# One transpose instead of two for the FFN input, with the split into high and low part moved behind it

## The diff under test

The normalised tokens `ln_tok` are transposed once, as fp32, 8 transposes for a chunk in place of 16 in fp32r. Each half of the channels is then taken out of PSUM by ScalarE, rounding to the high part, and by VectorE, subtracting that high part from the same bank. `hidden` waits half by half, and only with its first block of hidden units; its three products stand in another order, so that the low part of the input enters last. The tiles `lnt_hi`, `lnt_lo` and `ident_r` go, and with them `high`, `low` and `channels`.

```diff
@@ ScalarE
-            def high(f, b):
-                c = THIRDS * f + b
-                act.wait_ge(s5_ln, c + 1)
-                if not isinstance(c, int) or c >= 1:
-                    act.wait_ge(s5_tr, 2 * c - 1)
-                act.activation(lnt_hi[:, :, :], ln_tok[:, :, :], ACT.Copy).then_inc(s5_lnhi, 1)
-
-            def channels_low(f, b):
-                c = THIRDS * f + b
-                act.wait_ge(s5_tr, 2 * (c + 1))
-                act.activation(ln_lo[b][:, :, :], ps[:, 6:8, :], ACT.Copy).then_inc(s5_chlo, 1)
+            def channels_high(f, b):
+                c = THIRDS * f + b
+                for h in range(HALVES):
+                    act.wait_ge(s5_tr, HALVES * c + h + 1)
+                    act.activation(ln_hi[b][:, h, :], ps[:, h, :], ACT.Copy).then_inc(s5_chhi, 1)
...
-            high(0, 0)
-            channels_low(0, 0)
-            high(0, 1)
+            channels_high(0, 0)
             gelu(0, 0)
-            channels_low(0, 1)
+            channels_high(0, 1)
@@ VectorE
-            def low(f, b):
-                dve.wait_ge(s5_lnhi, THIRDS * f + b + 1)
-                dve.tensor_tensor(lnt_lo[:, :, :], ln_tok[:, :, :], lnt_hi[:, :, :].bitcast(f32), ALU.subtract).then_inc(s5_lnlo, 1)
...
-            def channels(f, b):
+            def channels_low(f, b):
                 c = THIRDS * f + b
-                dve.wait_ge(s5_tr, 2 * c + 1)
-                dve.tensor_copy(ln_hi[b][:, :, :], ps[:, 0:2, :]).then_inc(s5_chhi, 1)
+                for h in range(HALVES):
+                    dve.wait_ge(s5_chhi, HALVES * c + h + 1)
+                    dve.tensor_tensor(ln_lo[b][:, h, :], ps[:, h, :], ln_hi[b][:, h, :].bitcast(f32), ALU.subtract).then_inc(s5_chlo, 1)
@@ TensorE
             def transpose5(f, b):
                 c = THIRDS * f + b
-                for part_, src, ready, used, bank in ((0, lnt_hi, s5_lnhi, s5_chhi, 0), (1, lnt_lo, s5_lnlo, s5_chlo, 6)):
-                    pe.wait_ge(ready, c + 1)
+                pe.wait_ge(s5_ln, c + 1)
+                for h in range(HALVES):
                     if not isinstance(c, int) or c >= 1:
-                        pe.wait_ge(used, c)
-                    for h in range(HALVES):
-                        for j in range(TPC):
-                            ins = pe.transpose(ps[:, bank + h, j * P:(j + 1) * P].bitcast(f32r), src[:, j, h * P:(h + 1) * P], ident_r[:, :])
+                        pe.wait_ge(s5_chlo, HALVES * (c - 1) + h + 1)
+                    for j in range(TPC):
+                        ins = pe.transpose(ps[:, h, j * P:(j + 1) * P], ln_tok[:, j, h * P:(h + 1) * P], ident)
                     ins.then_inc(s5_tr, 1)
 
             def hidden(f, b):
                 c = THIRDS * f + b
-                pe.wait_ge(s5_chhi, c + 1)
-                pe.wait_ge(s5_chlo, c + 1)
                 for t in range(HT):
...
-                    products = [(w, x, h) for h in range(HALVES) for w, x in ((w1_hi, ln_hi), (w1_hi, ln_lo), (w1_lo, ln_hi))]
+                    products = [(w, x, h) for h in range(HALVES) for w, x in ((w1_hi, ln_hi), (w1_lo, ln_hi), (w1_hi, ln_lo))]
                     for i, (w, x, h) in enumerate(products):
+                        if t == 0 and i % 3 == 0:
+                            pe.wait_ge(s5_chhi, HALVES * c + h + 1)
+                        if t == 0 and x is ln_lo:
+                            pe.wait_ge(s5_chlo, HALVES * c + h + 1)
                         ins = pe.matmul(o, w[:, h, ws], x[b][:, h, :], start=i == 0, stop=i == len(products) - 1)
```

More of the change, by code:

```diff
@@ L173, in layer_kernel @@
         ln_tok = sb("ln_tok", [P, TPC, C])
-        lnt_hi, lnt_lo = (sb(f"lnt_{x}", [P, TPC, C], f32r) for x in ("hi", "lo"))
-        ident_r = sb("ident_r", [P, P], f32r)
         ln_hi = [sb(f"ln_hi{b}", [P, HALVES, CHUNK], f32r) for b in range(THIRDS)]
@@ L331, in layer_kernel @@
         s5_base = sem("s5_base")
-        ident_in = sem("ident_in")
-        s5_lnhi = sem("s5_lnhi")
-        s5_lnlo = sem("s5_lnlo")
         s5_tr = sem("s5_tr")
@@ L650, in stage5 @@
                 if two:
-                    high(*earlier(f, b, -2))
-                    channels_low(*earlier(f, b, -2))
+                    channels_high(*earlier(f, b, -2))
             act.wait_ge(s4_idx, 1)
-            high(0, 0)
-            channels_low(0, 0)
-            high(0, 1)
+            channels_high(0, 0)
             gelu(0, 0)
-            channels_low(0, 1)
+            channels_high(0, 1)
             for b in range(THIRDS):
@@ L1117, in stage5 @@
                     rows_in(*later(f, b, 2))
-                    low(*later(f, b, 2))
                 place_idx(f, b, ahead=not isinstance(f, int) or f < FSTEPS - 1)
@@ L1121, in stage5 @@
                 if two:
-                    channels(*later(f, b, 2))
+                    channels_low(*later(f, b, 2))
                     unrouted(*later(f, b, 2))
@@ L1129, in _ @@
             dve.tensor_copy(idx_get[:, :, :].rearrange("p b j -> p (b j)"), idx[:, 0:TPS]).then_inc(s5_idx, 1)
-            dve.tensor_copy(ident_r[:, :], ident).then_inc(ident_in, 1)
             rows_in(0, 0)
-            low(0, 0)
-            channels(0, 0)
+            channels_low(0, 0)
             rows_in(0, 1)
-            low(0, 1)
             unrouted(0, 0)
             splits(0, 0, range(0, 6))
-            channels(0, 1)
+            channels_low(0, 1)
             unrouted(0, 1)
@@ L1349, in stage5 @@
                 second(f, b, 1)
-            pe.wait_ge(ident_in, 1)
             transpose5(0, 0)
```

## The program it belongs to

```python
_, idx = jax.lax.top_k(weights, k)              # k = 4608, then kk = k - 1 are kept
sel = jnp.take_along_axis(x, sel_idx[:, :, None], axis=1)
h = jax.nn.gelu(jnp.einsum('bkd,dh->bkh', sel, w1) + b1)     # d = 256, h = 1024
y = jnp.einsum('bkh,hd->bkd', h, w2) + b2
y = y * w_sel[..., None]
processed = jnp.zeros_like(x).at[batch_idx, sel_idx].set(y)
return processed + x
```

## Where the time went without the edit

| what | value |
|---|---|
| time, median of 3 runs | 629.91 us |
| time of the profiled execution | 628.35 us |
| span of the profiled execution | 626.7 us |
| TensorE matmul busy in the span | 460.1 us, 73% |
| VectorE busy in the span | 453.2 us, 72% |
| ScalarE busy in the span | 262.4 us, 42% |
| chain that ended last: L1326 (`hidden`), L1340 (`second`), L1311 (`transpose5`) | 16%, 16%, 2% of the span |
| gelu of 128x512 by ScalarE, L631, mean of one | 689 ns |
| subtraction of 128x512 by VectorE, L1088, mean of one | 692 ns |
| matmul records of stage 5, first to last | 386.5 to 607 us |

### Profiler output for the unedited kernel

How to read it: one execution, slowest core, us unless ns; L and a number is a source line. 1 busy time by engine, 2 the same in 40 slices (tenths; PEclk the granted TensorE clock), 3 DMA queues, 4 the chain that set the end, 5 groups by cost and what they waited for, 6 DMA issues and landing times.

```text
span 626.7 us, 8161 instructions
## 1 busy us (share of the span) xinstructions
PE 460.1 (73%) x2612; PEld 363.0 (58%) x2612; DVE 453.2 (72%) x1103; ACT 262.4 (42%) x413; POOL 139.6 (22%) x118
## 2 busy tenths in 40 slices
PE   0799987959997976961000032999999999999970
PEld 0678876634654443540000022788989989989970
DVE  6799975983678879687689894887777777776410
ACT  2689995925452574752423001443242242233100
POOL 1123232000012112022005116003153252252050
PEclk9999999886997978976555555999999999999995
DMA  9999887111177497696990002001021121120010
GB/s 284 305 276 149 126 118 115 25 50 35 50 136 132 140 233 218 158 267 194 292 339 24 1 1 79 26 0 36 35 70 32 39 68 27 43 70 24 11 60 9
DMA packets 43559, 67.27 MB, mean 107 GB/s; under 512 B 4100, under 2 KB 33927, under 8 KB 43399
## 3 DMA queue, kind: packets, MB, share of 16 engines
q0 software_dynamic: 22944, 28.82, 25.4%
q1 hardware_dynamic: 20582, 38.04, 17.3%
HBM read 33.15 MB, written 23.92 MB: 91 GB/s over the span
## 4 chain that ended last, share of the span: by engine, by line
PE 61%; DVE 22%; issue 6%; ACT 4%; DMA 3%; POOL 1%; DVEq 1%; ACTq 0%; SPq 0%; POOLq 0%
PE ps L1326 16%; PE ps L1340 16%; PE ps L1161 10%; PE ps L1187 8%; DMA rows<-in_x 3%; PE ps L1174 2%; DVE stats L873 2%; DVE rows L908 2%; PE ps L1311 2%; DVE arena L1029 2%; ACT arena L506 2%; DVE arena L985 1%; DVE arena L988 1%; PE ps L1155 1%; ACT vabs L553 1%
## 5 line engine op out<-in xcount | busy, mean ns | idle before, releaser
L1161 PE MATMUL ps<-wq_s,arena 128*128 128x256 f32 x288 | 81.8, 433 | 17.8 <-ACT arena L575 17.8
L631 ACT ACTIVATE act_out<-ps,b_s 128x512 f32<-128x512 f32 x72 | 49.6, 689 | 89.8 <-PE ps L1326 89.8
L1340 PE MATMUL ps<-w_hi,hid_hi 128*128 128x256 f32 x288 | 81.3, 282 | 0.0
L1340 PE MATMUL ps<-w_hi,hid_lo 128*128 128x256 f32 x288 | 80.8, 281 | 0.0
L1340 PE MATMUL ps<-w_lo,hid_hi 128*128 128x256 f32 x288 | 80.7, 280 | 0.0
L1161 PEld LDWEIGHTS ps<-wq_s,arena 128*128 128x128 f32 x288 | 58.1, 213 | 35.0 <-ACT arena L575 19.5
L1187 PE MATMUL ps<-wv_s,vabs 128*128 128x265 f32 x288 | 68.5, 392 | 0.0
L453 POOL DMA_INDIRECT got<-token_table,idx_get x36 | 37.3, 1036 | 128.5 <-DVE res L1108 104.0
L438 POOL DMA_DIRECT2D rows<-in_x x18 | 23.1, 1289 | 166.3 <-DVE rows L908 165.2
L1187 PEld LDWEIGHTS ps<-wv_s,vabs 128*128 128x128 f32 x288 | 54.4, 193 | 9.2
L1326 PE MATMUL ps<-ln_hi,w_hi 128*128 128x512 f32 x144 | 57.9, 402 | 2.4 <-ACT ln_lo L644 1.2
(11 more groups left out here) (178 smaller groups left out, 856.8 us busy)
## 6 DMA issues: line engine op xcount, KB each, us to landing
rows<-bv_s POOLq DMA_DIRECT2D x18, 530.0 KB, 5.5
token_table<-rows SPq DMA_DIRECT2D x18, 530.0 KB, 4.0
rows<-in_x SPq DMA_DIRECT2D x18, 512.0 KB, 5.3
rows<-in_x POOLq DMA_DIRECT2D x18, 512.0 KB, 8.8
out_tokens<-vabs SPq DMA_DIRECT2D x18, 512.0 KB, 5.6
arena<-in_inv_basis SPq DMA_DIRECT2D x18, 256.0 KB, 2.7
w_raw<-in_w SPq DMA_DIRECT2D x2, 1024.0 KB, 6.3
arena<-in_fwd_basis SPq DMA_DIRECT2D x1, 1242.0 KB, 12.2
```

The lines of the kernel that those rows point to most:

```text
L631: act.activation(act_out[:, t % 4, :], ps[:, 2 + t % 2, :], ACT.Gelu_apprx_tanh, bias=b1_s[:, t:t + 1]).then_inc(s5_gelu, 1)
L1161: ins = pe.matmul(o, lhs[:, h * CHUNK + j * P:h * CHUNK + (j + 1) * P], w[:, h, :], start=False, stop=j % 2 == 1 and h == HALVES - 1)
L1340: ins = pe.matmul(o, x[b][:, t, js], w[:, t, :], start=t == 0 and x is hid_hi and w is w2_hi, stop=last)
```

## Expected

The prediction took TensorE to set the end in stage 5, without a gap from the second chunk to the last. Gains of 3.2 + 3.0 + 0.5 = 6.7 us gave 629.9 - 6.7 = 623.2 us, range 620.8 to 626.0 us.

## Timing with the edit

The edit saved 1.3% of the run time.

The changed kernel takes 621.56 us (median of 4 runs, 620.32 to 622.83), the kernel before 629.55 us (median of 4, 628.81 to 630.8). The ratio is 0.9871 with a 95% interval of 0.9844 to 0.9899: 8.0 us less. The profiled execution took 621.00 us.

What follows compares the result with a forecast made beforehand.

Steps and rivals of the forecast that it cites:

- The steady chunks: Stage 5, seven chunks: eight fp32 transposes replace 16 fp32r ones, 7 x (1.33 - 0.87) = 3.2 us saved.
- TensorE, not VectorE, sets the pace there: Stage 5, second chunk to last: waits run through TensorE without a gap, so work leaving its queue leaves the time.
- The slack in a steady chunk: Steady chunks: work moved between ScalarE and VectorE has slack, transposed input being needed only 5.68 us later.
- The start of chunk 0: Start of stage 5, split in the open: `hidden` starts near 387.2, 3.0 us earlier; eight transposes take 1.75 us.
- Chunk 1: Second chunk, waiting in the open: starting on the first half gains 0.8 us, late VectorE takes back 0.3 us.
- The strongest rival: Steady fp32 transposes don't overlap, 0.27 us each: seven chunks lose 6 us, start gains 3, 633 us; slower given 0.02.

## Looking back

### Why the prediction was right

The main cause: the change takes TensorE's work out of a part where TensorE has no idle time, and shortens the one place where the split lies in the open. The first gives 3.8 us (steady stretch 190.10 us before, 186.31 us after), the second as much (31.87 us from the normalised tokens of chunk 0 to the first product with `w2` before, 28.04 us after). The time went from 629.55 to 621.56 us; 623.2 us was predicted, with 620.8 to 626.0 us as the range. The mechanism was right in each term; the sum of 6.7 us was about 1 us too small against the 7.62 us of the traces.

- **The steady chunks: right, a little too small.** The prediction took 7 x (1.33 - 0.87) = 3.2 us from the rows of 16 fp32r transposes and of 8 fp32 transposes in the first stage. The fp32 transposes took 0.87 us here too. The period fell by 0.54 us, not 0.46: before the change the 48 matmuls behind the transposes took 0.06 to 0.11 us more than the 48 ahead of them (5.72 against 5.61 us, for one), and after it as long as those. That bit comes and goes with the fp32r transposes: with the old form put back in chunks 2 to 8 it is 5.72 us again, the period 23.94 us and the time 626.34 us. It isn't the new order of the three products: with the old order put back alone the period stayed at 23.38 us. Why the matmuls behind are slower, the runs don't show.
- **That TensorE, not VectorE, sets the pace there: shown.** Doubling the fp32 transposes of those chunks added 6.05 us (7 x 0.88 = 6.2). A subtraction of 1.2 us more on VectorE in each of them added nothing: 621.85 us. More work on ScalarE was not tried, but it was busy for only 7.6 of the 23.8 us of a steady chunk before, and the chain there holds no row of it.
- **The slack in a steady chunk: shown.** The prediction counted the moved copies and subtractions there as free, since the transposed input is needed only 5.68 us later. With the split by whole chunks, which makes that input ready 0.9 us later behind the transposes (2.46 us against 1.52 us), the steady stretch took 186.31 us all the same.
- **The start of chunk 0: right, with some luck in the hundredths.** Predicted were 3.0 us and a first product near 387.2 us; it came 2.9 us sooner, at 387.21 us. The rows divide this: 1.24 us for the rounding that no longer stands ahead of the transposes, 0.47 us for the transposes (2.44 to 1.97 us, where 1.75 was estimated, while TensorE started 0.16 us sooner than assumed), and 1.19 us for the copy, which now runs while the second half is transposed.
- **What the halves are worth.** With the split behind the transposes by whole chunks the kernel took 625.50 us, 3.9 us more. There the first product still came 3.31 us after the tokens, 1.6 us sooner than before the change, but 1.3 us later than with halves. What was won was lost again behind it: `hidden(0)` took 14.41 us (13.03 before the change) and chunk 1 14.37 us (13.93), so that the start took 32.1 us, as long as before the change. About 1 us of this loss is TensorE's clock (5 more products at half clock than before the change, 0.2 us each); without it transposing once, by whole chunks, would have saved about 0.8 us at the start, as an estimate.
- **Chunk 1: the right mechanism, both of its terms too small.** The prediction had 0.8 us from starting on the first half, less 0.3 us for late splits on VectorE. The first product of chunk 1 came 1.15 us sooner after `hidden(0)` (1.34 us against 2.49), and the rest of the chunk took 0.52 us longer (11.96 us against 11.44): 0.63 us net, near the predicted 0.5 us since the two errors partly cancel. VectorE did come late: in the chain after the change it holds chunk 1 from the subtraction at 401.17 us to the gelu at 406.62 us, and TensorE waits 0.49 us for that gelu. With the old order of the products the first block of chunk 1 took 0.3 us longer, but this wait was shorter and the chunk as long (13.28 us against 13.30).
- **Not in the prediction: the clock.** `hidden(0)` became 0.30 us shorter, with 6 products at half clock instead of 7. This is no steady gain: five profiles with the same start show 6, 6, 6, 8 and 9.
- **The strongest rival**, by which fp32 transposes don't overlap and take 0.27 us each, is refuted by the 110 ns that each added transpose cost.

The Trainium skill, page "TensorE: Matmul & The Clock Gate", section "Back-to-back issue gap", gives about 81 ns for one 128-column matmul in a stream of weight loads and matmuls. The trace agrees for the fp32r transposes, which have 128 columns: 1.33 us / 16 = 83 ns. The Trainium skill, page "FP8 and Floating Point Precision", section "TensorE Precision Notes", says that true FP32 takes four passes through the array. It says so of products; a transpose in fp32 didn't cost four times one in fp32r here, but 1.3 times: 109 ns against 83 ns.

Left open: how much of the 3.9 us that the whole-chunk split lost is TensorE's clock and not the copies. That kernel ran 6 more products at half clock than the changed one, 1.2 us. Filling TensorE's idle 1.3 us ahead of its first product with other transposes brought 625.50 to 624.57 us, within intervals that overlap.

### What to carry to other kernels

Where one engine is busy without a gap, price a change there by its queue alone: starts of rows before and after the group, times the number of chunks; work moved between engines with slack counted nothing here (1.2 us more on VectorE in each chunk left the steady stretch at 186.31 us). Look then for the few places where the pipeline isn't yet filled: there the latency of a chain counts in full, and cutting it into halves that follow each other was worth about as much here as the work removed from all seven steady chunks (3.9 us, of which some 1.2 us may be TensorE's clock, against 3.8 us). One fp32 transpose behind which the split is made beat two fp32r transposes of the parts: 109 ns against 2 x 83 ns, and the subtraction could read the same PSUM bank.

### What I had not expected of the hardware

- The moment at which TensorE's clock rises from half (0.50, 1.2 GHz) to full (1.00, 2.4 GHz) differs between executions that start in the same way: 4.65 us after the first transpose in the changed kernel, 5.9 us with the old way in chunks 2 to 8, 5.7 us with the old order of products, where TensorE was hardly idle in all three. Where it idled ahead of the first product, the rise came later: after some 7 us in the kernel before (1.2 us idle) and after 8.9 us with the whole-chunk split (1.3 us idle), in one profile each. Each 512-column product costs 0.43 us at half clock and 0.23 us at full, so the 6 to 9 products at half clock among those that start in the same way move the time by 0.6 us.
- With the whole-chunk split TensorE waits twice in chunk 1, 1.3 and 0.5 us. In one profile of this form, the one with the gap ahead of the first product filled, the clock then fell to half (0.50 from 406.6 to 408.6 us); in the other it stayed at 1.00.
